# The order of scores, weighing and transposes on TensorE in an attention kernel

## The diff under test

In the loop of `@block.tensor` the call of `weigh` moves ahead of the call of `score` in each round. The calls themselves, their waits, the order of `ENTRIES` and the loops of the other engines stay as they are.

```diff
             for step in range(-1, ALL_STEPS + 1):
                 for r in range(ROUNDS):
+                    if steps(step - 1):
+                        weigh(step - 1, r)
                     if steps(step + 1):
                         score(step + 1, r)
-                    if steps(step - 1):
-                        weigh(step - 1, r)
                     if steps(step):
                         turn(step, r)
                 if steps(step):
                     turn_inverse(step)
```

## What the kernel has to compute

```python
# B, S, DM, H, DH = 2, 2048, 256, 16, 64
scores = jnp.einsum('bhqd,bhkd->bhqk', q, k) / jnp.sqrt(jnp.float32(f))
scores = scores + alibi[None]
scores = jnp.where(causal == 0, -1000000000.0, scores)
weights = jax.nn.softmax(scores, axis=-1)
attn = jnp.einsum('bhqk,bhkd->bhqd', weights, v).transpose(0, 2, 1, 3)
...
x = _layernorm(x + attn_part)
x = _layernorm(x + ffn(x))
```

## Where the time went without the edit

| | before |
|---|---|
| median of 3 runs | 2629.46 us |
| the profiled execution, its own time | 2631.2 us |
| span of the profile | 2629.3 us |
| PE busy | 2535.7 us (96%) |
| PEld busy (weight loads) | 2152.7 us (82%) |
| DVE (VectorE) busy | 1714.7 us (65%) |
| ACT (ScalarE) busy | 1372.1 us (52%) |
| POOL (GpSimd) busy | 700.6 us (27%) |
| mean granted TensorE clock | 0.989 of full speed |

### One profiled run, no edit

The page is one execution under the profiler, slowest core; times in us unless marked ns, Lnnn a source line. Parts: engine busy times, 40 slices in busy tenths (PEclk is TensorE's granted clock), DMA queues, the critical chain, the costliest instruction groups (busy, mean ns, idle before and its releaser), DMA issues. The chain is left out here.

```text
span 2629.3 us, 57161 instructions
## 1 busy us (share of the span) xinstructions
PE 2535.7 (96%) x22246; PEld 2152.7 (82%) x22246; DVE 1714.7 (65%) x4484; ACT 1372.1 (52%) x2448; POOL 700.6 (27%) x488
## 2 busy tenths in 40 slices
PE   8999599999999999999999999999599999999998
PEld 6888488888888888888888888888588888888887
DVE  8888677777777777777777777776431731723613
ACT  2100266666666666666666666666243443434432
POOL 5767624314404404413422431400000000000000
PEclk9999799999999999999999999999899999999999
DMA  6766512212212212221221220211444544445444
GB/s 205 216 208 202 195 34 88 86 32 90 84 39 82 86 66 63 76 71 58 87 86 34 88 86 32 90 36 34 183 175 146 183 170 159 177 161 203 142 147 150
DMA packets 144177, 298.73 MB, mean 114 GB/s; under 512 B 20132, under 2 KB 63524, under 8 KB 135976
## 3 DMA queue, kind: packets, MB, share of 16 engines
q1 hardware_dynamic: 130760, 276.78, 30.7%
q10 hardware_dynamic: 13152, 18.26, 2.7%
HBM read 198.50 MB, written 96.47 MB: 112 GB/s over the span
## 5 line engine op out<-in xcount | busy, mean ns | idle before, releaser
L789 ACT ACTIVATE long_pt<-ps_ring 128x512 f32<-128x512 f32 (+1 forms) x448 | 242.7, 573 | 463.8 <-PE ps_ring L930 462.8
L842 DVE CUSTOM_DVE_ANT_0 long_rows<-ps_ring,bias,row_min 128x512 f32<-128x512 f32 (+3 forms) x640 | 398.3, 668 | 83.2 <-PE ps_ring L919 83.2
L780 ACT ACTIVATE long_rows<-long_rows,row_min 128x1152 f32<-128x1152 f32 (+7 forms) x256 | 414.8, 1631 | 8.5 <-DVE row_min L842 8.5
L930 PE MATMUL ps_ring<-ident,long_rows 128*128 128x128 f32 x3200 | 413.2, 277 | 2.2 <-ACT long_rows L780 1.6
L963 PE MATMUL ps_v<-long_pt,v 128*64 128x128 f32 x6400 | 405.7, 277 | 0.0
L963 PEld LDWEIGHTS ps_v<-long_pt,v 128*64 128x64 f32 x6400 | 344.1, 137 | 73.6 <-issue 64.7
L930 PEld LDWEIGHTS ps_ring<-ident,long_rows 128*128 128x128 f32 x3200 | 344.1, 140 | 54.8 <-issue 53.0
L872 DVE COPY long_pt<-ps_ring 128x512 f32<-128x512 f32 (+1 forms) x448 | 258.8, 602 | 110.8 <-PE ps_ring L930 110.5
L919 PE MATMUL ps_ring<-k_hi,q_hi 64*128 64x512 f32 (+2 forms) x1280 | 262.7, 405 | 25.9 <-DVE k_lo L827 25.1
L750 POOL CAST piece_hi<-piece 128x512 fp32r<-128x512 f32 x48 | 29.5, 614 | 965.6 <-DVE lo_max L878 514.2
L842 DVE CUSTOM_DVE_ANT_0 long_rows<-ps_ring,bias 128x512 f32<-128x512 f32 x256 | 166.7, 688 | 148.6 <-PE ps_ring L919 148.6
(11 more groups left out here) (128 smaller groups left out, 4800.0 us busy)
## 6 DMA issues: line engine op xcount, KB each, us to landing
slab_hi<-slab_scratch SPq DMA_DIRECT2D x100, 512.0 KB, 3.6
slab_lo<-slab_scratch SPq DMA_DIRECT2D x100, 512.0 KB, 4.5
qk_scratch<-turned_qk SPq DMA_DIRECT2D x256, 64.0 KB, 2.2
qk_scratch<-turned_qk ACTq DMA_DIRECT2D x256, 64.0 KB, 2.3
v_scratch<-v_rows SPq DMA_DIRECT2D x16, 1024.0 KB, 4.7
v<-v_scratch SPq DMA_DIRECT2D x16, 1024.0 KB, 6.2
attn_scratch<-o_turned SPq DMA_DIRECT2D x256, 64.0 KB, 1.6
hb_lo<-attn_scratch SPq DMA_DIRECT2D x16, 1024.0 KB, 10.1
```

Of the source, the lines that this page charges most:

```text
L780: act.activation(r, r, ACT.Exp, bias=row_min[:, t, head, last:last + 1], scale=-1.0, accum_out=row_sum[:, kind, head:head + 1]).then_inc(e ...
L789: act.activation(pt[kind][:, head, k0:k0 + k, :], ps[:, bank(e), 0:k * P].rearrange("p (k c) -> p k c", k=k), ACT.Copy).then_inc(out_by_ac ...
L842: dve.tensor_tensor_reduce(rows_of(step, kind)[:, head, k0:k0 + w], ps[:, bank(("s", unit, head)), 0:w], bias[:, of_pair(step) % 2, head, ...
L930: last = pe.transpose(ps[:, bank(e), j * P:(j + 1) * P], rows_of(step, kind)[:, head, (k0 + j) * P:(k0 + j + 1) * P], ident[:])
```

## On the chip

Slower: a run takes 7.0% more time than it did.

The changed kernel takes 2814.13 us (median of 4 runs, 2812.01 to 2818.12) against 2629.69 us for the kernel before in runs beside it: a ratio of 1.0701, with a 95% interval of 1.0686 to 1.0717. It is slower by 184 us.

A forecast was written before the change was run, and what follows sets the result against it. The prediction took TensorE to set the attention's pace, waiting in round 1 for VectorE's chain from scores to inverse: 127 steps x 1.5 = about 192 us, 2629.5 + 192 = 2821 us, range 2775 to 2860 us.

The forecast's parts named there:

- That TensorE sets the pace and no instruction is added: Attention: TensorE's matmuls run nearly without a gap, waiting only 12.6 us for VectorE's inverse; the change only reorders work.
- That only round 1 counts, and nothing waits in round 0: Only in round 1 does TensorE wait for VectorE's chain behind the scores; in round 0 VectorE need only finish for round 1.
- The growth of 1.5 us a step: Attention step: 2.12 us weighing plus 5.9 us chain less 6.51 us before; range 1.2 to 1.8 us, over 127 steps.
- The wait of 1.8 us before the inverse: Round 1: scores and transposes, 4.1 to 4.4 us, cover the chain; TensorE waits about 1.8 us where it waited 0.27.
- The way to a faster kernel: Round 1: early weighing frees the norm, the inverse is never late, about 2617 us; faster by over 0.2%: 4%.

## Looking back

### Why the prediction was right in direction and close in size

**The main cause.** The change took from TensorE the work that had covered VectorE's chain in round 1. TensorE runs in program order, and the transpose of the inverse stands last in a step; the inverse stands on VectorE behind six bias additions, which wait for round 1's scores. Before, TensorE had weighing and transposes to do between those scores and the inverse; with the weighing ahead of the scores only the transposes are left, and it waits for the inverse 152.0 us in 127 steps, where it had waited 13.7 us in 40. When TensorE was given a constant to transpose, so that it need not wait for the inverse, the kernel took 2654.3 us in place of 2814.1: 160 of the 184 us hang on this one dependence.

**That TensorE sets the pace and no instruction is added: held.** The attention has the same instruction counts and 1272.8 us of weight loads against 1276.0, and grew from 1518.0 to 1698.9 us; the stages around it kept their times.

**That only round 1 counts, and nothing waits in round 0: held for this change.** With the order changed in round 1 alone the kernel took 2813.8 us, as much as with both. The sentence that in round 0 nothing should wait was true only because of round 1's half: with the order changed in round 0 alone it took 2679.4 us, 50 us over the kernel before. VectorE is then late with its copies of round 0, and round 1's scores stretched from 1.94 to 2.37 us in one step, most likely in waiting for the banks that it still reads. In the full change the weighing stands in between, and this cost doesn't show.

**The growth of 1.5 us a step: 1.37 in the step it was read from, 1.42 on average.** The prediction let a step grow by the weighing that moved (2.12 us) and by the length of the chain from the first score to the inverse's transpose (5.9 us), less its length before (6.51 us). The weighing took 2.12 us again. The chain took 5.76 us, where its parts before add up to 5.92. Nearly all of the difference of 0.16 is in two terms. The six additions took 3.11 us up to the norm, not 3.17: in the kernel before, the norm came 0.67 us behind the last addition's start, in the changed kernel 0.61. The norm reads the weighing's result, and before the change the weighing ended only then (the transposes behind it start at 1214.84 us, the norm at 1214.96), which would explain the 0.06 us; the trace names no wait there. The other term is the norm itself: the prediction took off VectorE's 0.59 us of idle time and left the norm at its full 0.42 us, but with the transposes ready the copy starts 0.33 us behind the norm's start. Taken for all 127 steps, 1.37 in place of 1.5 us would have given some 18 us less than forecast; the forecast was only 7 us too high (2821 against 2814), so other steps grew by more. That part of the closeness is luck, since the sum was taken from one step.

**The wait of 1.8 us before the inverse: 1.63 in that step, 1.20 (152.0 / 127) on average.** Here the prediction left out a term. The idle time before TensorE's weight loads splits the cost: before the inverse it grew by 150 us (1.18 a step), and about 30 us more (0.24 a step) stand earlier, before transposes whose bank a bias addition still reads. With scores straight ahead of the transposes, the seven banks of the ring come free only at the pace of the additions. That wait makes the chain no longer, since TensorE would have waited for the inverse anyway; it can bear only where the inverse's wait is gone. With the constant in place of the inverse these 30 us are still there, and that kernel is 24 us over the one before; that the one is the cause of the other wasn't shown.

**The way to a faster kernel didn't come about.** It was that the weighing, done early, frees the norm, and that VectorE is then never late with the inverse. The weighing's early end does free the norm, but the norm stands on VectorE behind the additions, and these start at the scores. Moving one copy (0.41 us on average, an estimate from the starts of copies of 1 to 4 tiles) from ahead of the inverse to behind it gave 48 us back: VectorE has no slack in this chain.

TensorE did nothing else while it waited: in one step of the changed kernel it stood 1.63 us before the inverse's transpose (to 1324.86 us), and for the last 1.2 us of it the next weighing had all that it waits for, since VectorE had made its copies by 1318.35 us and the norm by 1323.64. The Trainium skill says on its page "PSUM — Partial Sum Buffer", section "Engine vs sequencer instructions", that the queues of the other engines are strictly first in, first out, and that TensorE can draw weight loads ahead but keeps its matmuls in program order. For TensorE's matmuls the trace agrees with these 1.63 us: the weighing's begin at 1325.20 us, behind the transpose.

### What to carry to other kernels

In a pipelined loop, ask of each engine's order not only what each piece waits for but what work covers the answer: from the first instruction that feeds another engine's chain to the instruction that needs its result, sum what the first engine still has to do, and compare it with the chain. Put what feeds the longest chain first and independent work behind it; here 2.1 us of independent matmuls, moved to the wrong side of the scores, cost 1.4 us a step. One timeline shows what there is to give: the other engine's idle time inside its chain (0.59 us here) comes off the cost, and that TensorE already stood 0.27 us before the result says that it had no cover to spare.

### What the runs showed that was not expected

The gaps didn't lower TensorE's clock. It now stands before the inverse for 1.2 us on average and 1.9 us at most in each step of about 13.4 us (1698.9 / 127), and the granted clock over the attention is 1.00 (2.4 GHz) as before; the row of the clock, in tenths (9 is 90% or more) over the 40 slices of the changed kernel's span, stays at 9 from the slice behind the attention's start on:

```profile
PEclk9999899999999999999999999999999999999999
```

The Trainium skill tells, on its page "TensorE: Matmul & The Clock Gate", section "A second HAM failure mode: psum-queue depth-cycling", of a kernel in which short idle times between groups of matmuls made the clock swing between its two levels. The trace here shows no such swing with these gaps: the granted clock is 1.00 over the whole attention.

The costs of the two halves didn't add up: round 0's half alone +50 us, round 1's half alone +184 us, both together +184 us.
